# Which row block visits the side blocks, and which engine makes them fp8, in a two-layer graph kernel

### What is the reference?

```python
h = jnp.maximum(_layernorm(x, axis=-1), 0.0)        # x: 8192 x 128
neigh1 = adj @ h                                    # adj: 8192 x 8192 of zeros and ones, fp32
x1 = swish(neigh1 @ W + b)
neigh2 = adj @ x1
x2 = swish(neigh2 @ W + b)
return x + x2
```

### Which lines change?

Thirteen side blocks in phase 1 become nineteen in three phases. Rows 2 to 10 keep one column in phase 1; rows 11 and 12 have their columns 0 and 1 visited in phase 2, rows 13 and 14 their columns 0 to 2 in phase 3, each row's columns summed in the same two banks. In phases 2 and 3 the side blocks and the "both" blocks are made fp8 by ScalarE, without a count of the ones; these fifteen are loaded again in the tail, where VectorE checks them for ones and ScalarE counts them. Where a slot of the fp8 ring was read by a fold, its next writer waits for that fold. SyncE's wait for the output stores moves behind its branch on the flag. One early unit goes from place 3 to place 4 of phase 7.

```diff
 SIDE_ROWS = tuple(range(2, RB - 1))
+SIDES_IN = {1: SIDE_ROWS[:9], 2: SIDE_ROWS[9:11], 3: SIDE_ROWS[11:]}
+SIDE_COLUMNS = {n: range(phase) for phase, rows in SIDES_IN.items() for n in rows}
+SIDE_PLACES = {2: ((0.12, 11, 0), (0.55, 11, 1), (0.65, 12, 0), (0.85, 12, 1)),
+               3: ((0.12, 13, 0), (0.3, 13, 1), (0.55, 13, 2), (0.65, 14, 0), (0.77, 14, 1), (0.9, 14, 2))}
...
-    known = list(range(1 if row in SIDE_ROWS else 0, row))
+    known = list(range(len(SIDE_COLUMNS.get(row, ())), row))
...
+    placed += [(at, 3, n, [(n, c, "side")]) for at, n, c in SIDE_PLACES.get(row, ())]
...
+def made_by_scalar(v):
+
+    return v.kind == "side" and v.phase > 1 or v.kind == "both" and v.phase in LATE_ROWS
+
 def counted_late(v):
 
-    return v.kind in LATE_KINDS or v.kind in ("pack", "lone") and v.row in (0,) + LATE_ROWS
+    return made_by_scalar(v) or v.kind in ("pack", "lone") and v.row in (0,) + LATE_ROWS
...
@@ sync
-            sp.wait_ge(out_stored, 16 * (RB + 1))
-
             sp.wait_ge(flag_ready, 1)
             general = sp.value_load(flag[0:1, 0:1], min_val=0, max_val=1)
             with sp.If(general == 1):
+                sp.wait_ge(out_stored, 16 * (RB + 1))
...
+            sp.wait_ge(out_stored, 16 * (RB + 1))
...
@@ scalar
+            def make_f8(i):
+
+                sc.wait_ge(visit_used, USED[i] - F8_SLOTS)
+                folded = folded_by(USED.index(USED[i] - F8_SLOTS))
+                if folded:
+                    sc.wait_ge(pack_steps, folded)
+                sc.wait_ge(chunk_loaded[LOAD_SLOT[i]], LOADED[i])
+                nc.scalar.activation(f8ring[:, F8_SLOT[i], :], loaded(i), ACT.Copy, scale=ONE8,
+                                     saturate=False).then_inc(scalar_took, 1)
...
-                if COUNTED[i]:
+                if BY_SCALAR[i]:
+                    make_f8(i)
+                elif COUNTED[i]:
                     count(i)
...
@@ vector
+            def check_side(i):
+
+                if CHECKS[i] > 1:
+                    ve.wait_ge(side_checked, CHECKS[i] - 1)
+                else:
+                    ve.wait_ge(pack_steps, len(PACK_STEPS))
+                ve.wait_ge(chunk_loaded[LOAD_SLOT[i]], LOADED[i])
+                k = COUNT_COLUMN[i]
+                nc.vector.scalar_tensor_tensor(out=folded[:, :].bitcast(f8), in0=loaded(i), scalar=1.0,
+                                               in1=code.broadcast_to([P, CHUNK]),
+                                               op0=ALU.is_equal, op1=ALU.mult, saturate=False,
+                                               accum_out=ones_direct[:, k:k + 1]).then_inc(side_checked, 1)
...
             for i, v in enumerate(VISITS[:MAIN]):
-                take(i)
+                if not BY_SCALAR[i]:
+                    take(i)
...
+            def check_sides(t, i):
+
+                own = [k for k in range(LATE_BY[t - 1] if t else 0, LATE_BY[t]) if LATE_OF[k] in CHECKED]
+                last = i == len(TAIL_ITEMS[t + 1][1]) - 1
+                for k in own[i:] if last else own[i:i + 1]:
+                    check_side(MAIN + k)
...
                 if i < len(TAIL_ITEMS[t][1]) - 1:
+                    if t:
+                        check_sides(t - 1, i)
...
                 tail_sum(t)
+                if t:
+                    check_sides(t - 1, i)
```

More of the change, by code:

```diff
@@ L66 @@
 LATE_ROWS = (2, 3)
-LATE_KINDS = ("side",)
 LATE_SLOTS = 4
@@ L106, in phase_visits @@
     runs = [[c for c in (2 * g, 2 * g + 1) if c >= row] for g in range(row // 2, GR)]
-    known = list(range(1 if row in SIDE_ROWS else 0, row))
+    known = list(range(len(SIDE_COLUMNS.get(row, ())), row))
     if row == 1 and SIDE_ROWS:
         order = [(1, c, kind_of(1, c)) for run in runs for c in run]
[L110 to L113, removed]
+        sides = [(n, 0, "side") for n in SIDES_IN[1]]
+        step = (len(order) - SIDES_FROM) / len(sides)
+        placed = [(k, v) for k, v in enumerate(order)]
+        placed += [(SIDES_FROM - 0.5 + k * step, v) for k, v in enumerate(sides)]
+        mixed = [v for _, v in sorted(placed)]
         return mixed + [(1, 0, "both")]
@@ L123 @@
 MAIN = len(VISITS)
+def made_by_scalar(v):
+    return v.kind == "side" and v.phase > 1 or v.kind == "both" and v.phase in LATE_ROWS
 def counted_late(v):
-    return v.kind in LATE_KINDS or v.kind in ("pack", "lone") and v.row in (0,) + LATE_ROWS
+    return made_by_scalar(v) or v.kind in ("pack", "lone") and v.row in (0,) + LATE_ROWS
 LATE_OF = [i for i, v in enumerate(VISITS) if counted_late(v)]
+CHECKED = [i for i in LATE_OF if made_by_scalar(VISITS[i])]
+OTHERS = [i for i in LATE_OF if i not in CHECKED]
+LATE_OF = [i for _, i in sorted([((k + 0.5) / len(CHECKED), i) for k, i in enumerate(CHECKED)] +
+                                [((k + 0.5) / len(OTHERS), i) for k, i in enumerate(OTHERS)])]
 VISITS += [Visit(RB, at, VISITS[i].row, VISITS[i].c, "count") for at, i in enumerate(LATE_OF)]
@@ L154 @@
 COUNTED = [not counted_late(v) and (v.row > 0 and v.kind != "first" or v.kind in ("again", "count")) for v in VISITS]
-VECTOR_TOOK = running(v.kind != "count" for v in VISITS)
-SCALAR_TOOK = running(COUNTED)
-USED = VECTOR_TOOK
+BY_SCALAR = [v.kind != "count" and made_by_scalar(v) for v in VISITS]
+VECTOR_TOOK = running(v.kind != "count" and not a for v, a in zip(VISITS, BY_SCALAR))
+SCALAR_TOOK = running(a or counted for a, counted in zip(BY_SCALAR, COUNTED))
+USED = running(v.kind != "count" for v in VISITS)
 F8_SLOT = [(u - 1) % F8_SLOTS for u in USED]
@@ L169 @@
 SIDES = [i for i, v in enumerate(VISITS) if v.kind == "side"]
+SIDE_ENDS = [i for i in SIDES if VISITS[i].c == SIDE_COLUMNS[VISITS[i].row][-1]]
 def packed_groups(row):
@@ L186 @@
 DIRECT = len(COUNT_COLUMN)
+CHECKS = running(i >= MAIN and LATE_OF[i - MAIN] in CHECKED for i in range(len(VISITS)))
 COUNT_COLUMN.update({MAIN + k: COUNT_COLUMN[i] for k, i in enumerate(LATE_OF) if i in COUNT_COLUMN})
-TAKES = [i for i, v in enumerate(VISITS) if v.kind != "count"]
+TAKES = [i for i, v in enumerate(VISITS) if v.kind != "count" and not BY_SCALAR[i]]
 TAKE_AFTER = {i: j for i, j in zip(TAKES, TAKES[1:])}
@@ L199, with folded_by @@
 PACK_STEP = {step: k for k, step in enumerate(PACK_STEPS)}
+def folded_by(i):
+    v = VISITS[i]
+    if v.kind == "pack":
+        return PACK_STEP[INDEX[v.row, v.c | 1, "pack"], 4] + 1
+    return PACK_STEP[TAKE_AFTER[i], 3] + 1 if v.kind == "lone" else 0
 UNPACK_AT = {(phase, at - UNPACK_LEAD): n for n, (phase, at, _, _) in enumerate(EARLY_UNITS)}
@@ L293, in graph_block @@
         counts_made = sem("counts_made")
+        side_checked = sem("side_checked")
         pack_steps = sem("pack_steps")
@@ L376, in in_halves, with side_banks @@
             return buf.rearrange("p (a n) -> p a n", a=2)
+        def side_banks(n):
+            phase = len(SIDE_COLUMNS[SIDE_ROWS[n]])
+            if phase == 1:
+                return bank_first[0] if n % 2 else bank_again, bank_unit[n % 2]
+            return bank_again, bank_both[(phase + 1) % 2]
         block = ctx.enter_context(nc.Block())
@@ L392, in load_block @@
                 if before is not None:
-                    if VISITS[before].kind != "count":
+                    if VISITS[before].kind != "count" and not BY_SCALAR[before]:
                         sp.wait_ge(vector_took, VECTOR_TOOK[before])
-                    if COUNTED[before]:
+                    if BY_SCALAR[before] or COUNTED[before]:
                         sp.wait_ge(scalar_took, SCALAR_TOOK[before])
+                    if before >= MAIN and CHECKS[before]:
+                        sp.wait_ge(side_checked, CHECKS[before])
                 sp.dma_start(loaded(i), adj[v.row, v.c]).then_inc(chunk_loaded[LOAD_SLOT[i]], 16)
@@ L493, in side_copies @@
             def side_copies(i):
-                n, row = SIDES.index(i), VISITS[i].row
+                row = VISITS[i].row
+                n = SIDE_ROWS.index(row)
                 sc.wait_ge(side_first, n + 1)
-                nc.scalar.activation(parked(row), in_halves((bank_first[0] if n % 2 else bank_again)[:, :]),
+                nc.scalar.activation(parked(row), in_halves(side_banks(n)[0][:, :]),
                                      ACT.Copy, scale=UNSCALE).then_inc(side_parked, 1)
                 sc.wait_ge(visit_used, USED[i])
-                nc.scalar.activation(acc[:, row, :], bank_unit[n % 2][:, :], ACT.Copy, scale=UNSCALE)\
+                nc.scalar.activation(acc[:, row, :], side_banks(n)[1][:, :], ACT.Copy, scale=UNSCALE)\
                   .then_inc(side_copied, 1)
+            def make_f8(i):
[6 more added lines that the diff above has]
+                                     saturate=False).then_inc(scalar_took, 1)
             def count(i):
@@ L548, in _ @@
                     copy_x1_sums(v.phase - 1)
-                if COUNTED[i]:
+                if BY_SCALAR[i]:
+                    make_f8(i)
+                elif COUNTED[i]:
                     count(i)
-                if i - 2 in SIDES:
```

(47 more changed lines are left out.)

### What does the profiler show before the change?

One profiled execution on the slowest core, in us unless ns is written; L12 is line 12 of the kernel. 1 busy time (PEld: TensorE's weight loads), 2 busy tenths in 40 slices (PEclk: granted clock), 3 DMA queues, 4 the chain that ended last, 5 costly groups with the idle time before them and its releaser, 6 DMA issues.

```text
span 967.6 us, 12426 instructions
## 1 busy us (share of the span) xinstructions
PE 923.3 (95%) x4354; PEld 431.9 (45%) x4354; DVE 736.6 (76%) x1254; ACT 621.9 (64%) x903; POOL 0.2 (0%) x4
## 2 busy tenths in 40 slices
PE   2879999998999999999999999999999999999997
PEld 0334443444444444444444444444444444545554
DVE  7988889999999988978878798877878533343455
ACT  6946641159798885949586878585848246785711
POOL 0000000000000000000000000000000000000000
PEclk9899999999999999999999999999999999999999
DMA  9999999999999998989899989898989495998601
GB/s 380 400 420 421 421 421 420 422 420 415 386 404 400 408 385 326 395 309 376 317 391 329 413 352 396 323 396 335 374 309 345 195 379 209 422 410 339 245 23 57
DMA packets 48449, 340.73 MB, mean 352 GB/s; under 512 B 5376, under 2 KB 5888, under 8 KB 7808
## 3 DMA queue, kind: packets, MB, share of 16 engines
q1 hardware_dynamic: 48384, 339.89, 88.1%
HBM read 335.68 MB, written 4.19 MB: 351 GB/s over the span
## 4 chain that ended last, share of the span: by engine, by line
PE 82%; DMA 9%; DVE 7%; issue 1%; ACT 0%; DVEq 0%; SPq 0%
PE bank_first L1007 34%; PE bank_unit L1044 21%; PE bank_both L1014 19%; DMA adj_ring<-adj_dram 7%; DVE f_ring L698 2%; PE bank_again L1014 2%; PE bank_z L982 2%; DMA x_parts<-adj_dram 2%; PE bank_unit L1034 1%; DVE unpacked L653 1%; DVE f_ring L693 1%; DVE folded L715 1%; PE bank_again L1034 1%; PE bank_first L1034 1%; PE bank_first L982 1%
## 5 line engine op out<-in xcount | busy, mean ns | idle before, releaser
L1007 PE MATMUL bank_first<-f_ring,h_parts 128*128 128x512 fp8e4 x1944 | 502.7, 383 | 35.4 <-DVE h_parts L681 21.6
L693 DVE SCALAR_TENSOR_TENSOR f_ring<-adj_ring,columns 128x2048 fp8e4<-128x2048 f32 x140 | 318.3, 2287 | 36.5 <-PE bank_both L1014 26.9
L1007 PEld LDWEIGHTS bank_first<-f_ring,h_parts 128*128 128x128 f16 x1944 | 190.2, 99 | 270.5 <-issue 25.5
L512 ACT ACTIVATE signs<-adj_ring 128x2048 uint8<-128x2048 uint32 x126 | 239.9, 1904 | 75.4 <-DMA adj_ring<-adj_dram 74.2
L1014 PE MATMUL bank_both<-f_ring,x_parts 128*128 128x512 fp8e4 x856 | 255.5, 380 | 0.0
L1044 PE MATMUL bank_unit<-unpacked,x_parts 128*128 128x512 fp8e4 x992 | 219.7, 379 | 0.0
L520 ACT ACTIVATE signs<-adj_ring 128x1024 uint8<-128x1024 uint32 x172 | 192.1, 1120 | 12.7 <-DMA adj_ring<-adj_dram 10.8
L698 DVE TENSOR_SCALAR f_ring<-adj_ring 128x2048 fp8e4<-128x2048 f32 x122 | 148.2, 1221 | 24.2 <-PE bank_both L1014 12.8
L1044 PEld LDWEIGHTS bank_unit<-unpacked,x_parts 128*128 128x128 f16 x992 | 97.0, 98 | 113.7
L748 DVE TENSOR_SCALAR unpacked<-packed 128x128 uint32<-128x128 uint32 (+1 forms) x340 | 61.9, 253 | 88.9 <-PE bank_unit L1044 88.9
L1014 PEld LDWEIGHTS bank_both<-f_ring,x_parts 128*128 128x128 f16 x856 | 83.9, 98 | 101.7 <-issue 1.2
(11 more groups left out here) (76 smaller groups left out, 355.1 us busy)
## 6 DMA issues: line engine op xcount, KB each, us to landing
adj_ring<-adj_dram SPq DMA_DIRECT2D x262, 1024.0 KB, 8.4
h_parts<-adj_dram SPq DMA_DIRECT2D x44, 1024.0 KB, 7.5
x_parts<-adj_dram SPq DMA_DIRECT2D x6, 1024.0 KB, 24.2
acc<-x_dram SPq DMA_DIRECT2D x4, 1024.0 KB, 10.0
adj_ring<-x_dram SPq DMA_DIRECT2D x1, 4096.0 KB, 12.1
out_dram<-adj_ring SPq DMA_DIRECT2D x15, 256.0 KB, 2.0
out_dram<-adj_ring SPq DMA_DIRECT2D x2, 128.0 KB, 1.8
w_sb<-w_dram SPq DMA_DIRECT2D x1, 64.0 KB, 20.4
```

What stands on the lines that cost most here:

```text
L512: nc.scalar.activation(signs[:, SCALAR_TOOK[i] % 2, :], words, ACT.Sign, accum_out=filled_direct[:, k:k + 1]).then_inc(scalar_took, 1)
L693: nc.vector.scalar_tensor_tensor(out=to, in0=word, scalar=1.0, in1=code.broadcast_to([P, CHUNK]), op0=ALU.is_equal, op1=ALU.mult, saturate ...
L1007: last = nc.tensor.matmul(bank_first[v.row % 2][:, :], part[:, v.c * TPC + t, :], adj_tile, start=i == FIRST_OF[v.row] and t == 0 and part ...
```

### How long did it take before?

| what | before |
| --- | --- |
| median of 3 runs | 971.1 us |
| the profiled execution: its time, its span | 969.36 us, 967.6 us |
| TensorE busy (matmuls) | 923.3 us, 95% |
| VectorE busy | 736.6 us, 76% |
| ScalarE busy | 621.9 us, 64% |
| DMA moved | 340.73 MB, mean 352 GB/s |
| chain that ended last | PE 82%, DMA 9%, DVE 7% |

### What did the forecast say?

TensorE's work was taken as fixed, with the DMA queue setting the pace where it idles; 8.5 us of idle and slow time plus about 0.5 us at the end gave 9 us: 962 us, between 957 and 969.

### What happened to the run time?

Change in run time: +0.68%.

The changed kernel takes 977.31 us (median of 6 runs, 975.56 to 978.29), the kernel before 970.84 us beside it (6 runs). The ratio is 1.0068, 95% interval 1.0056 to 1.0079: 6.5 us slower, where 9 us faster was forecast. The profiled span goes from 967.6 to 975.3 us.

The account below looks back on a forecast made before the run.

Parts of the forecast that it names:

- TensorE does the same work: Whole kernel: each of ten moved row-and-column blocks costs sixteen matmuls wherever it stands, so only TensorE's idle and slow time changes.
- moving sixteen-matmul blocks from phase 1 into phases 2 and 3 wins 8.5 of 11.5 us: Row blocks 1 to 3: 9.9 us idle plus 1.6 us slow clock; 3 us stays, 8.5 us is won.
- fifteen blocks go to ScalarE at about 1.9 us: Ten moved blocks and five known blocks of rows 2 and 3 leave VectorE (2.29 us each) for hardly used ScalarE.
- fifteen checks return at 2.29 us: In the tail: the blocks' checks come back to VectorE, fifteen times 2.29, 34 us.
- 34 us of checks fit behind a TensorE that is always busy: In the tail: VectorE, busy 17.71 of 50 us, has room for the checks behind an always busy TensorE.
- The rival: In the tail: each of fifteen checks delays unpacking or sums by 0.8 us, 12 us lost, 974 us; slower given 0.10.
- reading the flag during the last store wins 0.5 us: At the end: SyncE reads the flag while the last store, issued 3.8 us before the end, is under way; about 0.5 us.

### Why was the prediction wrong?

The main cause of the measured 6.5 us is that the thirteen blocks checked again in the tail hold their load slots until VectorE has read them, one row after ScalarE's count. (The tail is the end of the run, from the first packed unit that TensorE works off to the last row's product.) With four slots for these late loads the next loads then come late, ScalarE's counts wait for them, the swish stands behind the counts, and VectorE's residual, unpacking and next check behind the swish, until TensorE has nothing unpacked. The tail grew from 187.98 to 199.77 us. With a fifth late slot and every check kept it was 187.98 us again, and the kernel took 964.80 us, 0.9960 times the kernel before beside it, where the changed kernel took 977.31 us, 1.0068 times.

- That TensorE does the same work, so that only its idle and slow time can change: right, 4354 matmuls before and after, 923.3 against 923.2 us busy. That total hides two opposite changes: up to the tail the matmuls became some 3 us shorter, and in the tail 3.0 us longer.
- That moving sixteen-matmul blocks from phase 1 into phases 2 and 3 wins 8.5 of 11.5 us: the mechanism is right, the size too large. The tail starts 5.5 us earlier (771.51 to 766.01 us). TensorE's idle time from 70 us to there falls from 9.9 to 5.5 us, not to 3, and its matmuls there are 1.1 us shorter, where 1.6 us were to be had from the clock. Of the idle time 2.0 us stay in 140 to 180 us, 1.2 in 220 to 260 and 1.4 in 380 to 420. The last piece does not look like the queue's: the forecast counted 1.36 us in 340 to 380 among those at a DMA share of 1.00 or 1.01, but the share there was 0.90, and 1.36 us stand in 380 to 420 after the change, at 0.91. With all checks left out the kernel was 6.35 us faster than the one before, so without the tail the forecast's direction would have stood.
- That fifteen blocks go to ScalarE at about 1.9 us, and fifteen checks return at 2.29 us: thirteen, since column 0 of rows 2 and 3 is already a side block and only three known blocks remain there. The prices were right, 1.907 us for one and 2.281 us for a check.
- That 34 us of checks fit behind a TensorE that is always busy: this is the step that failed. It compared VectorE's busy time with its room, and that sum is even true: the same checks on a slot that nothing waits for left the tail at 187.98 us and the kernel at 964.30. What it left out is that a check is a second reader of the slot. Holding the slots with a check of 64 words alone cost 3.3 us of tail; hold and work together cost 11.8, because the check's 2.3 us are then a leg of the ring of waits. The trace of before had a sign of it: SyncE's late loads waited 56.8 us and 23.1 us for ScalarE's two kinds of count to free their slots between 766 and 930 us, so the late loads were already waiting for slots, and the change gave each checked slot a later reader.
- The rival, that each check holds up unpacking or the sums in the tail by 0.8 us and 12 us are lost: unpacking was indeed held up, and the size came out so, 11.8 us or 0.9 us for each of thirteen checks. But no check cost that by itself: with the same checks on an idle slot the loss was nothing, and from 766 to 930 us TensorE waited for VectorE five times and not thirteen. That the two sizes agree is luck.
- That reading the flag during the last store wins 0.5 us: not shown; no row gave the size. In the profile the end grew from 2.95 to 4.36 us, but with the wait put back it was 5.33 us and the kernel took 980.59 us, 1.0122 times the one before against 1.0068 with the wait moved. So the moved wait did not cost the time; whether it wins any stays open.

### What carries over to other kernels?

Work that is moved to an engine with room is free only if nothing is held for it: ask which buffer it reads, who else frees that buffer, and what waits for the next load. Where a ring of slots gains a second, later reader, count the slots again before counting busy time; here one more slot of 1 MB took 11.8 us out of the tail. And where engines, each working in its own order, wait on each other in a ring, a delay at any leg goes round it, even that of an engine that is half idle: VectorE was busy for 102.9 of the tail's 199.8 us.

### What did the runs show of the hardware?

A late load of 1 MB that was issued to an empty queue took 4.81 us from issue to landing, with two more issued behind it within 1 us (4.7 us at least over the tail), while the full queue moved 420 GB/s from 70 to 180 us, 2.5 us for each 1 MB. So a slot that comes free late costs more than its share of the stream. The Trainium skill, "SBUF — State Buffer", section "The DMA setup-cost knee", gives each transfer some 2 us that do not depend on its size, and its fit would make 1 MB about 4.4 us, an estimate; its own measured point, 330 to 340 GB/s for 1 MB, would make it about 3.1 us. The 4.81 us of the trace lie nearer to the fit, but none of these late loads was without others behind it.

The delays of the two parts of a check did not add: its work alone cost 0.00 us of tail, the hold alone 3.3 us, both together 11.8 us.
